# Unread products on TensorE in two idle stretches, and four expert tables on four column groups of one bank

### What does this kernel compute?

```python
weights = take_along_axis(original, topk_idx, axis=1)
counts = bincount(topk_idx.reshape(-1), length=E)
flat_idx = topk_idx.reshape(-1)                    # expert numbers 0..7
routed_in = xf[flat_idx] * weights.reshape(-1, 1)  # rows 0..7 of xf
h = silu(grouped_mm(routed_in, w1, counts)) * grouped_mm(routed_in, w3, counts)
routed_out = grouped_mm(h, w2, counts)
shared = silu(xf @ sw1.T) * (xf @ sw3.T) @ sw2.T
out = shared.at[flat_idx].add(routed_out)
```

### What does the change do?

`keep_running(n)` issues n products of 128x128 by 128x512 from a state buffer into a bank whose content nothing reads at that time. Twelve stand ahead of the first tile's work, six between the two halves of the count, and one behind the last `ffn_up3`. The four tables become one step `tables()`, in which each product writes 8 partitions of its own column group of bank 0; it stands where the second of the four stood, and the other three places are empty. The copies to rows follow as one step of four activations, and the spreading takes eight transfers of half the width in place of four.

```diff
-        tab_rows = carve("tab_rows", E, 2, E * HID)
+        tab_rows = carve("tab_rows", P, 4 * HID)
...
                 for s in range(2):
-                    for kind in range(2):
-                        sp.dma_start(tab[s * PAIRS:(s + 1) * PAIRS, kind, :],
-                                     tab_rows[:, kind, :].rearrange("e (g n) -> e g n", g=E)).then_inc(tab_in, 16)
+                    for b in range(4):
+                        half = slice((b % 2) * HID // 2, (b % 2 + 1) * HID // 2)
+                        sp.dma_start(tab[s * PAIRS:(s + 1) * PAIRS, b // 2, half],
+                                     tab_rows[b * BL:b * BL + E, :].rearrange("e (g n) -> e g n", g=E)).then_inc(tab_in, 16)
...
-            def table_rows(b):
-
-                act.wait_ge(tabbed[b], 1)
+            def table_rows():
+
+                act.wait_ge(tabbed, 1)
                 done(act, "summed", at_tile(TILES - 1))
-                act.activation(tab_rows[:, b // 2, (b % 2) * 512:(b % 2 + 1) * 512], bank[TABLE_BANKS[b]][0:E, :], ACT.Copy).then_inc(tab_rowed[b], 1)
+                for b in range(4):
+                    last = act.activation(tab_rows[b * BL:b * BL + E, :], bank[0][b * BL:b * BL + E, :], ACT.Copy)
+                last.then_inc(tab_rowed, 1)
...
             exp_scores(at_tile(23))
-            table_rows(1)
             square_h2(at_tile(22))
...
             square_out(at_tile(23))
-            table_rows(0)
+            table_rows()
             square_h2(at_tile(23))
...
             exp_gates(1, EARLY, TILES)
-            table_rows(2)
-            table_rows(3)
             evacuate_g(at_tile(23))
...
-            def table(b):
+            def tables():
 
                 pe.wait_ge(experts_in, 16)
...
-                w = (w1, w3)[b // 2]
                 for c in range(2):
-                    last = pe.matmul(bank[TABLE_BANKS[b]][0:E, :], z_first[:, c, 0:E], w[:, c, (b % 2) * 4:(b % 2 + 1) * 4, :],
-                                     start=(c == 0), stop=(c == 1))
-                last.then_inc(tabbed[b], 1)
+                    for b in range(4):
+                        w = (w1, w3)[b // 2]
+                        last = pe.matmul(bank[0][b * BL:b * BL + E, :], z_first[:, c, 0:E], w[:, c, :, (b % 2) * HID // 2:(b % 2 + 1) * HID // 2],
+                                         start=(c == 0), stop=(c == 1), tile_position=(0, b * BL))
+                last.then_inc(tabbed, 1)
+
+            def keep_running(n):
+
+                for _ in range(n):
+                    pe.matmul(qvu[:, :], state[1][:, 0, :], state[1][:].rearrange("p c n -> p (c n)"), start=True, stop=True)
 
             def count_chosen():
 
-                pe.wait_ge(tab_rowed[2], 1)
+                done(pe, "h0ced", at_tile(TILES - 1))
                 pe.wait_ge(route, COUNT_EARLY)
                 pe.matmul(bank[3][:, 0:E], ones, mine[:], start=True, stop=False)
+                done(pe, "qsed", at_tile(TILES - 1))
+                keep_running(6)
                 pe.wait_ge(route, COUNT_READY)
                 pe.matmul(bank[3][:, 0:E], ones, mine_late[:], start=False, stop=True).then_inc(counted, 1)
...
+            pe.wait_ge(state_zero, 1)
+            done(pe, "exped", at_tile(0))
+            keep_running(12)
             pe.wait_ge(const_in, 16)
             transpose_maxima(at_tile(0))
...
             transpose_u(at_tile(22))
-            table(1)
             transpose_z(at_tile(21))
...
             ffn_up1(at_tile(22))
-            table(0)
+            tables()
             project_out(at_tile(23))
             ffn_up3(at_tile(22))
             transpose_g(at_tile(22))
-            table(2)
             ffn_down(at_tile(22))
             transpose_z(at_tile(23))
             ffn_up1(at_tile(23))
-            table(3)
             count_chosen()
             ffn_up3(at_tile(23))
+            keep_running(1)
             transpose_g(at_tile(23))
```

More of the change, by code:

```diff
@@ L246, in audio_tower @@
         names += "pairwed pairw2ed pairTed pairTevac looked rtanhed acced".split()
-        tabbed, tab_rowed = [sem(f"tabbed{b}") for b in range(4)], [sem(f"tab_rowed{b}") for b in range(4)]
+        tabbed, tab_rowed = sem("tabbed"), sem("tab_rowed")
         route, gate_exp, counted, table_ready, w_summed, hsummed, hsumT_pe, hsumT_act, final_pe, final_dve = (
@@ L394, in load_tables @@
             def load_tables():
-                for b in range(4):
-                    sp.wait_ge(tab_rowed[b], 1)
+                sp.wait_ge(tab_rowed, 1)
                 done(sp, "summed", at_tile(TILES - 1))
                 for s in range(2):
-                    for kind in range(2):
-                        sp.dma_start(tab[s * PAIRS:(s + 1) * PAIRS, kind, :],
-                                     tab_rows[:, kind, :].rearrange("e (g n) -> e g n", g=E)).then_inc(tab_in, 16)
+                    for b in range(4):
+                        half = slice((b % 2) * HID // 2, (b % 2 + 1) * HID // 2)
+                        sp.dma_start(tab[s * PAIRS:(s + 1) * PAIRS, b // 2, half],
+                                     tab_rows[b * BL:b * BL + E, :].rearrange("e (g n) -> e g n", g=E)).then_inc(tab_in, 16)
             def load_pos(tile):
@@ L588, in table_operands @@
             def table_operands():
-                pool.wait_ge(tab_in, 64)
+                pool.wait_ge(tab_in, 128)
                 pool.tensor_tensor(tab_13[:], tab[:, 0, :], tab[:, 1, :], ALU.mult).then_inc(table_ready, 1)
@@ L1253, in ffn_down @@
                 last.then_inc(S["downed"], 1)
-            def table(b):
+            def tables():
                 pe.wait_ge(experts_in, 16)
[L1258 to L1265, removed]
-                w = (w1, w3)[b // 2]
-                for c in range(2):
-                    last = pe.matmul(bank[TABLE_BANKS[b]][0:E, :], z_first[:, c, 0:E], w[:, c, (b % 2) * 4:(b % 2 + 1) * 4, :],
-                                     start=(c == 0), stop=(c == 1))
-                last.then_inc(tabbed[b], 1)
+                done(pe, "reluedv", at_tile(TILES - 1))
+                for c in range(2):
+                    for b in range(4):
[6 more added lines that the diff above has]
+                    pe.matmul(qvu[:, :], state[1][:, 0, :], state[1][:].rearrange("p c n -> p (c n)"), start=True, stop=True)
             def count_chosen():
-                pe.wait_ge(tab_rowed[2], 1)
+                done(pe, "h0ced", at_tile(TILES - 1))
                 pe.wait_ge(route, COUNT_EARLY)
                 pe.matmul(bank[3][:, 0:E], ones, mine[:], start=True, stop=False)
+                done(pe, "qsed", at_tile(TILES - 1))
+                keep_running(6)
                 pe.wait_ge(route, COUNT_READY)
@@ L2045, in _ @@
             dve.tensor_tensor(first8_out[:], bank[3][0:E, 0:D], first8[:], ALU.add).then_inc(final_dve, 1)
-TABLE_BANKS = (0, 1, 3, 1)
 TABLE_READY = 6
```

### What does the profiler show before the change?

How to read it: one execution, slowest core, us unless ns; L and a number is a source line. 1 busy time by engine, 2 the same in 40 slices (tenths; PEclk the granted TensorE clock), 3 DMA queues, 4 the chain that set the end, 5 groups by cost and what they waited for, 6 DMA issues and landing times.

```text
span 581.9 us, 10103 instructions
## 1 busy us (share of the span) xinstructions
PE 513.3 (88%) x2542; PEld 291.2 (50%) x2542; DVE 485.3 (83%) x1466; ACT 399.7 (69%) x937; POOL 298.0 (51%) x521
## 2 busy tenths in 40 slices
PE   0089989999999999999999999999999889985797
PEld 0024454555555555555555555555565555552453
DVE  5939988999999999999999999999988897646351
ACT  0277978878787878787878787878787677442131
POOL 0016255675667566756675667566835454441131
PEclk9999989999999999999999999999999999998598
DMA  7999898866897779777967797779784930020000
GB/s 310 310 367 295 258 240 282 219 226 194 210 285 224 215 197 286 226 196 209 292 218 209 202 280 234 197 208 293 173 304 104 302 58 11 10 82 18 5 0 1
DMA packets 39784, 115.61 MB, mean 199 GB/s; under 512 B 16833, under 2 KB 23313, under 8 KB 36369
## 3 DMA queue, kind: packets, MB, share of 16 engines
q1 hardware_dynamic: 39618, 115.23, 67.6%
q10 hardware_dynamic: 144, 0.13, 0.1%
HBM read 111.93 MB, written 3.09 MB: 198 GB/s over the span
## 4 chain that ended last, share of the span: by engine, by line
PE 42%; DVE 22%; issue 10%; DMA 9%; POOL 7%; ACT 6%; SPq 3%; DVEq 0%; POOLq 0%; ACTq 0%
PE psum L1184 9%; DVE product L1534 9%; PE psum L1142 7%; DMA xx<-in_x 5%; PE psum L1167 4%; DMA xt<-in_x 4%; PE psum L1220 4%; POOL offset L512 3%; DVE max L1549 2%; PE psum L1291 2%; POOL rstd L500 2%; PE psum L1252 2%; DVE max L1551 2%; PE psum L1233 2%; PE psum L1300 2%
## 5 line engine op out<-in xcount | busy, mean ns | idle before, releaser
L1534 DVE CUSTOM_DVE_ANT_0 product<-xt,psum,wproj_row 128x256 f32<-128x256 f32 x384 | 161.3, 475 | 6.6 <-DMA xt<-in_x 4.0
L1184 PE MATMUL psum<-mats,aT 128*128 128x512 f32 x288 | 137.2, 599 | 1.1 <-DVE state L1617 0.6
L1142 PE MATMUL psum<-xx,spread 128*32 128x512 f32 x768 | 90.3, 612 | 3.3 <-issue 2.0
L739 ACT ACTIVATE xx<-xx 128x4096 f32<-128x4096 f32 x24 | 86.5, 3606 | 8.4 <-DMA xx<-in_x 8.4
L1167 PE MATMUL psum<-mats,stats 128*128 128x256 f32 x288 | 68.2, 386 | 8.3 <-ACT stats L766 8.1
L1184 PEld LDWEIGHTS psum<-mats,aT 128*128 128x128 f32 x288 | 51.4, 192 | 40.3 <-issue 37.9
L1167 PEld LDWEIGHTS psum<-mats,stats 128*128 128x128 f32 x288 | 52.9, 190 | 24.1 <-ACT stats L766 16.4
L567 POOL TENSOR_TENSOR decayed<-state,decay 128x256 f32<-128x256 f32 x24 | 32.4, 1348 | 55.5 <-DVE state L1612 55.5
L500 POOL TENSOR_TENSOR rstd<-ve,const 128x1 f32<-128x1 f32 x96 | 52.9, 551 | 7.5
L1545 DVE TENSOR_TENSOR max<-xt 128x2048 f32<-128x2048 f32 x24 | 55.8, 2324 | 0.2 <-DMA xt<-in_x 0.2
L1142 PEld LDWEIGHTS psum<-xx,spread 128*32 128x32 f32 x768 | 23.3, 112 | 64.5 <-issue 62.5
(11 more groups left out here) (182 smaller groups left out, 1047.3 us busy)
## 6 DMA issues: line engine op xcount, KB each, us to landing
xx<-in_x SPq DMA_DIRECT2D x92, 512.0 KB, 12.2
xt<-in_x SPq DMA_DIRECT2D x22, 2048.0 KB, 9.0
pos<-in_L_tok_pos_emb SPq DMA_DIRECT2D x24, 128.0 KB, 2.7
tower_out<-h SPq DMA_DIRECT2D x23, 128.0 KB, 2.3
mats<-in_mats SPq DMA_DIRECT2D x1, 2828.0 KB, 16.4
xt<-in_x SPq DMA_DIRECT2D x4, 512.0 KB, 7.3
xt<-in_experts SPq DMA_DIRECT2D x1, 2048.0 KB, 9.8
weight<-expo SPq DMA_DIRECT2D x96, 2.0 KB, 7.9
```

What stands on the lines that cost most here:

```text
L739: act.activation(xx[p][:, 1, :], xx[p][:, 0, :], ACT.Square).then_inc(S["squared"], 1)
L1142: last = pe.matmul(bank[0][s * BL:(s + 1) * BL, :], spread[:, s, j, :], xx[p][:, :, col:col + D], start=(j == 0), stop=(j == JR - 1), tile ...
L1184: last = pe.matmul(to, aT[:, c, :], w[:, c, :], start=(c == 0), stop=(c == 1))
L1534: last = dve.tensor_tensor_reduce(out=product[:, j, :], in0=xt[p][:, c * D:(c + 1) * D], in1=wproj_p[:, 0:D], scale=1.0, scalar=wproj_b, o ...
```

### What were the times without the change?

| what | us |
|---|---|
| median of 3 runs | 585.17 (581.37 to 585.56) |
| profiled execution: time | 584.07 |
| profiled execution: span | 581.9 |
| TensorE busy | 513.3 (88% of the span) |
| VectorE busy | 485.3 (83%) |
| ScalarE busy | 399.7 (69%) |
| GpSimd busy | 298.0 (51%) |
| mean granted TensorE clock | 0.979 |

### What was expected?

The prediction took TensorE to bound both ends of the kernel. Savings of 1.6 (first sums) + 0.9 and 0.2 (tables) + 2.6 (late products) = 5.3 us gave 579.9 us, range 575.5 to 584.5.

### Did it help?

The edit cost 0.61% of the run time.

| | kernel before | changed kernel |
|---|---|---|
| median of 20 runs each, us | 583.05 | 586.71 |
| lowest to highest, us | 580.27 to 589.41 | 583.87 to 593.50 |
| ratio, 95% interval | | 1.0061 [1.0038, 1.0084] |
| profiled execution: time / span, us | 584.07 / 581.9 | 587.76 / 585.6 |

The kernel is 0.6% slower, about 3.6 us by the ratio. The forecast was 579.9 us, and its range (575.5 to 584.5) does not hold 586.71.

The account below looks back on a forecast made before the run.

Parts of the forecast that it names:

- The first sums save 3 us, of which 1.6 count.: Kernel start: twelve early products save the first sums about 3 us; the next step awaits the large weight matrix, so 1.6.
- All four tables take about the time of one.: Kernel end: on four column groups all four tables take about one stretch of 1.88 us, instead of four in sequence.
- The table that leaves the path saves 0.9 us.: Table at 501.5 us leaves the path; the transposition behind it waits for its input until 502.4 us: 0.9 us saved.
- The other tables and the copies net to 0.2 us saved.: Table at 522.8 us mostly hides an evacuation wait; four row copies on ScalarE delay the last layer norm: 0.2 us net.
- The late products give 2.6 us.: From 530.5 us: six products fill TensorE's idle 5.28 us; 4 us lost to the slow clock, 2.6 counted as won back.
- Slower, if the idle products outlast the wait they fill, hold the sums and the count by 2 us each, and the clock falls anyway.: Strongest way to slower, at first sums and count: held 2 us each, clock falls anyway, 587 us; chance of slower 0.05.

### Why was the prediction wrong?

The forecast was 579.9 us, 5.3 us faster than the 585.17 then known; measured were 586.71 against 583.05 us, 0.6% or 3.6 us slower. The main cause: in the places where the change takes a wait or work away from TensorE, the next step waits for something else, so little time is won, and behind the idle time so made the engine's clock falls from 2.4 to 1.2 GHz. The clearest case is the end: with the tables short, the FFN product that carries the last gates ends 2.00 us later (counted from tile 22's FFN input), 0.33 us by the wait for an evacuation and 1.67 us because three groups of products run at the lower clock, and 1.74 us of that reach the first routed step. At the start the first sums' gain is lost, as the second sums' inputs are not ready earlier; there the clock also falls (5.34 us for the second sums instead of 3.64), but how much of the start's loss that is stays open. Each part was run by itself: the twelve early products alone made the kernel 2.2 us slower (ratio 1.0037 [1.0008, 1.0066]), the tables alone 1.6 us by the ratio and 1.0 by the medians (1.0027 [0.9996, 1.0058], so not clear of 1), and the late products alone made it 2.6 us faster by the ratio and 1.6 by the medians (0.9955 [0.9926, 0.9984]).

- **"The first sums save 3 us, of which 1.6 count."** The first half was right in this profile: they take 3.64 instead of 6.58 us. The step that failed is that a part of it would reach the end. The next step, on the large weight matrix, did start 2.4 us earlier (36.66 instead of 39.02 us), but the second tile's sums stay at 55 us. They wait for ScalarE's squares and GpSimd's spread weights, and these wait for transfers: the squares were released by a DMA at 50.87 us before and 51.17 after, the position rows, which GpSimd adds ahead of the spread weights, at 51.29 and 52.53. In the kernel before, these inputs were ready 0.46 us before the second sums began, so no more than that could be won unless they came earlier, and they did not. With the twelve products TensorE sits idle 2.89 us there, which it did not before, and the clock falls to a mean of 0.57 from 56 to 60 us. With three more products in that idle stretch the clock stayed at 1.00 and the sums took 3.64 us. That kernel's median was 584.18 us against 585.98 without the filling, but the intervals overlap, and its profiled execution still reached tile 4 at 111.39 us, against 109.58 before. The start varies by up to 3.4 us between executions of the same program, and so does the place where the clock falls: in another kernel with the same start it fell during the first sums, which took 5.34 us. So how much of the 2.2 us the clock takes there stays open. The Trainium skill, page "TensorE: Matmul & The Clock Gate", section "HAM oscillation — how this bites in real kernels", describes waits for DMA between bursts of products after which the engine starts cold again; this trace agrees in part, with 2.89 us of wait and 5.34 us for the sums behind it, but the clock was still 1.00 when they began and fell about 1 us later.
- **"All four tables take about the time of one."** Right: 1.90 us for sixteen pieces, where four took 1.88. The Trainium skill, page "TensorEngine Tiling (Array Packing)", section "Theoretical Speedup", gives up to four times for a dimension of at most 32; the trace agrees, with sixteen pieces in the time of four.
- **"The table that leaves the path saves 0.9 us."** From tile 23's sums to the transposition of tile 22's FFN input it saved 0.08 us (32.98 to 32.90 in the two profiles): the transposition that followed the table came 0.7 us earlier, as forecast, but the attention behind it then waited 0.44 us for VectorE's state, so that 0.13 us were left there.
- **"The other tables and the copies net to 0.2 us saved."** This was the wrong sign at the end. The forecast saw that one table hides a wait and that the copies delay a layer norm; it left out that the clock falls when TensorE has nothing to do in that wait. The four copies take 2.37 us in a row on ScalarE and hold an evacuation, so TensorE waits 2.05 us for it, and the table's products that had run in that wait are gone. The clock falls to 0.50, and the next FFN product takes 2.13 instead of 1.16 us. The last tile's gates come out of this product, and the count starts as much later: 22.59 us behind tile 22's FFN input instead of 20.53. From that input to the first routed step the changed kernel needs 30.28 us against 28.54; with the tables alone it is 30.14. With the copies moved behind, the wait is 1.34 us and the part takes 27.86 and 28.61 us in two executions, late products included, but the FFN product still takes 2.13 and 1.91 us. In all four profiles with the old tables it takes 1.16 us: their products had kept the clock up.
- **"The late products give 2.6 us."** The size was right for these products by themselves: 2.6 us by the ratio, 1.6 by the medians. Not all of the working was: the FFN product that fell from 2.05 to 1.11 us brought nothing, as the next step waits for VectorE (24.49 us behind tile 22's input against 24.50), and in the one profile, the slowest of 12 runs, the first routed tiles stayed slow. The step that failed is adding this term to the others. In the changed kernel the clock has already fallen when the six products start; they take 6.30 us instead of 5.40, bring the clock back, and it falls again behind them (0.53 from 544 to 548 us), so the last product takes 2.07 us as before. This too differs between executions: with the copies moved behind, it took 1.13 us in one and 2.07 in the other. But over its 20 runs the changed kernel's mean granted clock, 0.971 to 0.985, shows nothing of the rise that the late products alone gave (0.982 to 0.997, against 0.971 to 0.988 in the kernel before).
- **"Slower, if the idle products outlast the wait they fill, hold the sums and the count by 2 us each, and the clock falls anyway."** The time named for this, 587 us, was close by luck. Only the fall of the clock came true: the first sums still waited 1.85 us behind the twelve products, and the count 1.09 us behind the six.

The parts alone give 2.2 + 1.6 - 2.6 = 1.2 us, where 3.6 were measured. By the widths of the intervals the sum is uncertain by an estimated 3 us, so the times do not show that the parts fail to add; the trace of the lost clock speaks for it. With the second sums' idle time filled and the copies moved behind, the changed kernel took 583.95 us against 583.02 (1.0005 [0.9975, 1.0034], where the changed kernel had 1.0061 [1.0038, 1.0084]), so these two places hold most of its loss, whatever the clock's share in it.

### What carries over to other kernels?

A product that is saved in front of a wait is only worth what the wait leaves, and its place becomes idle time behind which TensorE's clock can fall; before shortening work, look at how long before its start the next step's inputs were ready (here 0.46 us, where 1.6 were counted on) and at the granted clock behind it. Unread products pay where the wait they fill is fixed by another engine and dense work follows: seven of them ahead of the routed part gave 0.45% alone (0.27% by the medians). Terms that act through the clock should be added with care, since an idle stretch ahead of them can take their effect away, as the last FFN product (2.07 us again) suggests; try each part of such a change by itself.

### What did the runs show of the hardware that was not expected?

The clock does not need a long empty stretch to fall: in the changed kernel the granted clock came to 0.50 after 2.05 us of idle time and half a us of work behind it, in a stretch (524 to 528 us) in which TensorE was busy for 1.78 of 4 us, and with the copies moved behind after gaps of 1.34 and 0.61 us with short products between them. Products of a buffer that holds only zeros raise the clock too: the twelve early ones, whose operand VectorE had set to zero, took 12.89 us for 24 pieces, and the first sums behind them took 3.64 us instead of 6.58; so it was in four of the five profiles that have these products, while in the fifth the clock fell again during the sums. The granted clock is recorded as 1.00 in the stretches before the first sums of the kernel before, although their 6.58 us show that they ran slowly; there the durations decide. One execution of a program says little about the start: the clock fell at 44 us in two kernels whose start is that of the kernel before, where it had not fallen. And the steady part passes a delay on unchanged: from tile 4 to tile 19 all eight profiled kernels took 291.32 to 291.41 us.
